# Flamingo gated cross-attention with a mixture of experts, one core: value projections, expert reads, last copies and the layout of the up results rearranged

### Which function is being tuned?

```python
# x [2,256,128], context [2,512,128], 16 heads of 8; FFN: 8 experts, 128 -> 512 -> 128, top 2
h = layernorm(x)
q, k, v = h @ Wq.T + bq, ctx @ Wk.T + bk, ctx @ Wv.T + bv       # split into heads
a = softmax(q k^T / sqrt(8)) v                                    # per batch and head
x = x + tanh(g_xattn) * (a @ Wo.T + bo)
h = layernorm(x)
rw = softmax(mean over tokens(h) @ Wr + br)                       # one routing per batch element
i, p = top2(rw); s = softmax(p)
out = sum over the two experts e of s_e * (gelu(h @ W1[e] + b1[e]) @ W2[e] + b2[e])
x = x + tanh(g_ffn) * (layernorm(out + h) * gamma + beta)
```

### Which lines change?

The value projection of batch element 0 goes ahead of the first transposes, that of element 1 from the first unit of the loop to the prologue; both copies of values go to the prologue as well, and the filler matmuls of the first two units become 2 and 2 (from none and 4). In the loop the two halves of the row scores are issued on either side of a bankB score. DVE reads both expert indices in one go and picks up both first-layer weights; it also takes over from ACT the second-layer weights' scaling (w2e), the last two copies of the attention output (oT), the last attnT copy and the last first-layer pick-up. The eight up results of a batch element lie in four banks, two to a bank, so none waits for a gelu of its own element.

```diff
             def gelu(b, n):
-                act.wait_ge(up_done, 2 * FT * b + n + 1)
...
+                act.wait_ge(up_done, 2 * FT * b + (n | 1) + 1)
+                if n % FT == 0:
                     act.wait_ge(w1e_ready, 6 * b + 3 * (n // FT + 1))
-                nc.scalar.activation(hid[:, b, n, :], upBank[n % 4][:, 0:S], ACT.Gelu,
+                nc.scalar.activation(hid[:, b, n, :], upBank[n // 2][:, (n % 2) * S:(n % 2 + 1) * S], ACT.Gelu,
...
             act_copy(kT[:, 0, :], T0b[:, 0:C]).then_inc(t0_read, 1)
+            v_copy(0)
             stack_copy(1)
+            v_copy(1)
             act.wait_ge(ld_rest, 16)
             nc.scalar.activation(tg[:, :], gates, ACT.Tanh).then_inc(tanh_ready, 1)
-            v_copy(0)
...
-                if i == 0:
-                    v_copy(1)
                 exps(i, 3)
...
-                if i == UNITS - 1:
-                    o_copy(("Oq", 6))
...
-            experts = load_experts(0)
-            o_copy(("Oq", 7))
-            gelu(0, 0)
-            gelu(0, 1)
-            attnT_copy(1)
-            pick_down(0, 0, experts)
...
+            for n in range(2 * FT):
+                gelu(0, n)
             h2T_copy(1)
-            gelu(0, 7)
-            experts = load_experts(1)
-            pick_up_last(experts)
             for n in range(2 * FT):
-                if n == 4:
-                    pick_down(1, 0, experts)
-                if n == 6:
-                    pick_down(1, 1, experts)
                 gelu(1, n)
...
+            def load_experts(b):
+
+                dve.wait_ge(idx_ready, b + 1)
+                for e in range(2):
+                    chosen_expert[b, e] = nc.vector.value_load(idx[0:1, b, e:e + 1], min_val=0, max_val=E - 1)
...
+            def pick_down(b, s):
+
+                dve.wait_ge(ld_w2, 16 * PIECES)
+                nc.vector.tensor_scalar(w2e[:, b, s, :], w2s[:, bass.ds(chosen_expert[b, s] * F, F)],
+                                        sc[:, b, 5 + s:6 + s], None, ALU.mult).then_inc(w2e_ready, 1)
+
+            def last_o_copy(n):
+
+                dve.wait_ge(pv_done, n + 1)
+                dve.wait_ge(t0_filled, uses_up_to(T0_ORDER, ("O", 2)))
+                nc.vector.tensor_copy(oT[:, n % 2, :], (bankV if n == 6 else lastV)[:, 0:S]).then_inc(oT_ready, 1)
+
+            def attnT_copy(b):
+
+                dve.wait_ge(t0_filled, uses_up_to(T0_ORDER, ("attnT", b)))
+                nc.vector.tensor_copy(attnT[:, b, :], T0[:, 0:S]).then_inc(t0_read, 1)
...
-                if i == 12:
-                    second_stats(0)
                 if EARLY.get(i) == ("router", 0):
                     route_logits(0)
                 if i + 1 < UNITS:
                     qB_copy(i + 1)
+                if i == 12:
+                    second_stats(0)
                 if EARLY.get(i) == ("router", 0):
                     route_index(0)
-                    pick_up(0, 0)
...
+                if i == 14:
+                    load_experts(0)
+                    pick_up(0, 0)
                 if i in LATE and LATE[i][0] == "O":
                     o_sums(LATE[i])
                     o_norm(LATE[i])
+            pick_up(0, 1)
             route_top(0)
-            pick_up(0, 1)
+            last_o_copy(6)
             o_sums(("Oq", 6))
             o_norm(("Oq", 6))
+            last_o_copy(7)
             route_shares(0)
+            pick_down(0, 0)
             o_sums(("Oq", 7))
             o_norm(("Oq", 7))
+            pick_down(0, 1)
+            attnT_copy(1)
+            pick_bias(0)
+            ffn_base(0)
             residual(1)
             second_stats(1)
             mean_and_variance(B + 1)
             variance_eps(B + 1)
-            pick_bias(0)
-            ffn_base(0)
             second_norm(1)
             route_logits(1)
             route_index(1)
+            load_experts(1)
             pick_up(1, 0)
+            pick_up(1, 1)
             route_top(1)
-            load_expert(1, 1)
             route_shares(1)
+            pick_down(1, 0)
+            pick_down(1, 1)
             pick_bias(1)
             ffn_base(1)
...
             def up(b, n):
...
+                if b == 0 and n == 6:
+                    pe.wait_ge(p_ready, CH * UNITS)
+                if b == 1:
+                    pe.wait_ge(hid_ready, (n | 1) + 1)
...
             context_project(1, kBank, 0, kp_done)
+            pe.wait_ge(ld_wvo, 16)
+            pe.wait_ge(kf_ready, 1)
+            context_project(0, vBank, 2 * D, vp_done)
             stack(0)
             scores_a(0, 0)
             scores_a(0, 1)
             stack(1)
-            pe.wait_ge(kf_ready, 1)
-            pe.wait_ge(ld_wvo, 16)
-            context_project(0, vBank, 2 * D, vp_done)
+            pe.wait_ge(kf_ready, 2)
+            context_project(1, vBank, 2 * D, vp_done)
             scores_a(1, 0)
...
-            pe.wait_ge(kf_ready, 2)
-            fill(4)
+            pe.wait_ge(vx_ready, 2)
+            fill(3)
             max_stack(0)
...
             for i in range(UNITS):
                 q, r = (i - 2) // 2, 2 * (i % 2)
+                if i + LEAD < UNITS:
+                    scores_a(i + LEAD, 0, (1,))
                 scores_b(i, 0)
                 if i + LEAD < UNITS:
-                    scores_a(i + LEAD, 0)
+                    scores_a(i + LEAD, 0, (0,))
...
-                if i == 0:
-                    context_project(1, vBank, 2 * D, vp_done)
-                if i == 1:
-                    pe.wait_ge(vx_ready, 2)
-                    fill(4)
+                if q < 0:
+                    fill(2)
...
-            up(0, 0)
             values(QUADS - 1, 0)
             values(QUADS - 1, 1)
             small(("Oq", 6))
             values(QUADS - 1, 2)
             values(QUADS - 1, 3)
+            up(0, 0)
             up(0, 1)
             small(("Oq", 7))
             up(0, 2)
             small(("attnT", 1))
             up(0, 3)
             small(("proj", 1))
-            for n in range(3):
+            for n in range(4, 2 * FT):
+                up(0, n)
+            for n in range(5):
                 down(0, n)
-                up(0, n + 4)
             add_base(0)
             small(("h2T", 1))
-            down(0, 3)
+            down(0, 5)
             small(("router", 1))
...
-            for n in range(FT + AHEAD):
+            for n in range(2 * FT):
                 up(1, n)
             for n in range(FT):
                 down(1, n)
-                if n + FT + AHEAD < 2 * FT:
-                    up(1, n + FT + AHEAD)
```

More of the change, by code:

```diff
@@ L38 @@
 GROUPS = UNITS // GROUP
-AHEAD = 4
 PIECES = 4
@@ L182, in build @@
         k_transposed, q_transposed = sem("k_transposed"), sem("q_transposed")
-        w1e_last = sem("w1e_last")
         x2_ready = sem("x2_ready")
@@ L473, in o_copy @@
                 before = O_ORDER.index(name) - 1
[L474 to L482, removed]
+                act.wait_ge(pv_done, 2 * n + 2)
+                if before >= 0:
+                    act.wait_ge(t0_filled, uses_up_to(T0_ORDER, O_ORDER[before]))
+                act_copy(oT[:, :, :], bankV[:, :].rearrange("p (n s) -> p n s", n=2)).then_inc(oT_ready, 1)
             def attnT_copy(b):
@@ L492, in h2T_copy @@
                                      accum_out=hsum[:, b:b + 1]).then_inc(t0_read, 1)
[L494 to L514, removed]
             def gelu(b, n):
-                act.wait_ge(up_done, 2 * FT * b + n + 1)
-                if b == 1 and n == FT:
-                    act.wait_ge(w1e_last, 2)
-                elif n % FT == 0:
+                act.wait_ge(up_done, 2 * FT * b + (n | 1) + 1)
+                if n % FT == 0:
                     act.wait_ge(w1e_ready, 6 * b + 3 * (n // FT + 1))
-                nc.scalar.activation(hid[:, b, n, :], upBank[n % 4][:, 0:S], ACT.Gelu,
+                nc.scalar.activation(hid[:, b, n, :], upBank[n // 2][:, (n % 2) * S:(n % 2 + 1) * S], ACT.Gelu,
                                      bias=b1e[:, b, n // FT, n % FT:n % FT + 1]).then_inc(hid_ready, 1)
@@ L782, in pick_up @@
                 dve.wait_ge(ld_col, 16)
-                load_expert(b, s)
                 e = chosen_expert[b, s]
@@ L939, in stack, with scores_a_head, scores_a @@
                                identb, t0_filled)
-            def scores_a(i, t):
+            def scores_a_head(i, t, j):
+                rows = slice(j * HB, (j + 1) * HB)
+                return nc.tensor.matmul(pairA[(PAIRS * i + t) % PAIRS][:, j, :], qT[rows, i, t * P:(t + 1) * P],
+                                        kT[rows, i, :], start=True, stop=True)
+            def scores_a(i, t, js=(1, 0)):
                 c = PAIRS * i + t
+                if js[0] == 0:
+                    return scores_a_head(i, t, 0).then_inc(a_filled, 1)
                 if c == 0:
@@ L954, in scores_a @@
                     pe.wait_ge(a_read, c - PAIRS + 1)
[L955 to L959, removed]
+                last = scores_a_head(i, t, 1)
```

(29 more changed lines are left out.)

### What does the profiler show before the change?

The page is one execution under the profiler, slowest core; times in us unless marked ns, Lnnn a source line. Parts: engine busy times, 40 slices in busy tenths (PEclk is TensorE's granted clock), DMA queues, the critical chain, the costliest instruction groups (busy, mean ns, idle before and its releaser), DMA issues.

```text
span 89.3 us, 2088 instructions
## 1 busy us (share of the span) xinstructions
PE 77.9 (87%) x697; PEld 42.1 (47%) x697; DVE 67.0 (75%) x165; ACT 56.2 (63%) x115; POOL 44.4 (50%) x116
## 2 busy tenths in 40 slices
PE   4959579978799999999999999779999998999920
PEld 1238455444244343533435343234334796989920
DVE  3388579997899999899998879964843382557681
ACT  0054445656977779587795788696964773399200
POOL 6670888857276775657744640437120060721340
PEclk9999999999999999999999999999999999999999
DMA  1887999576606237062298970000000000000001
GB/s 32 280 287 169 356 366 198 117 150 91 123 0 117 59 57 123 11 117 59 41 95 229 398 301 7 0 0 0 0 7 0 0 0 0 0 4 4 29 29 59
DMA packets 14090, 8.74 MB, mean 98 GB/s; under 512 B 11648, under 2 KB 12672, under 8 KB 14080
## 3 DMA queue, kind: packets, MB, share of 16 engines
q1 hardware_dynamic: 13504, 8.02, 36.8%
q10 hardware_dynamic: 576, 0.60, 2.0%
HBM read 5.60 MB, written 0.26 MB: 66 GB/s over the span
## 4 chain that ended last, share of the span: by engine, by line
PE 61%; DVE 15%; ACT 8%; issue 7%; DMA 3%; POOL 1%; POOLq 1%; DVEq 0%; ACTq 0%
PE bankV L994 12%; PE bankB L982 11%; PE T L906 8%; PE pairA L957 7%; PE pairA L1040 4%; DVE nmax L667 4%; ACT pr L465 3%; DMA xs<-x_in 3%; PE bankV L893 3%; PE pairA L994 2%; DVE stats L594 2%; PE bankB L1040 2%; PE pairA L1055 2%; ACT oT L427 2%; DVE h L610 2%
## 5 line engine op out<-in xcount | busy, mean ns | idle before, releaser
L465 ACT ACTIVATE pr<-bankB 128x512 f32<-128x512 f32 x64 | 35.0, 597 | 10.2 <-PE bankB L982 9.7
L667 DVE TENSOR_REDUCE nmax<-pairA 128x2 f32<-128x1024 f32 x32 | 38.3, 1222 | 2.8 <-PE pairA L957 2.1
L982 PE MATMUL bankB<-qB,kT 64*128 64x256 bf16 x128 | 21.0, 272 | 1.6 <-ACT pr L465 1.4
L994 PE MATMUL bankV<-pr,vx 128*9 128x256 f32 x224 | 17.3, 381 | 0.4 <-ACT oT L427 0.4
L957 PE MATMUL pairA<-kT,qT 64*128 64x512 bf16 x64 | 16.6, 379 | 0.8 <-ACT kT L427 0.8
L982 PEld LDWEIGHTS bankB<-qB,kT 64*128 64x128 bf16 x128 | 7.1, 94 | 11.8 <-issue 3.5
L321 POOL TENSOR_TENSOR rstd<-veps,half 128x2 f32<-128x2 f32 (+1 forms) x8 | 5.0, 629 | 13.3 <-DVE veps L605 8.2
L345 POOL CAST qst<-nmax 128x4 bf16<-128x4 f32 x14 | 2.8, 202 | 15.6 <-DVE nmax L667 15.6
L1040 PE MATMUL pairA<-h2T,w1e 128*128 128x256 f32 x24 | 6.7, 388 | 0.0
L994 PEld LDWEIGHTS bankV<-pr,vx 128*9 128x9 f32 x224 | 3.4, 88 | 6.1 <-issue 5.9
L522 ACT ACTIVATE pr<-pairA,b1e 128x256 f32<-128x256 f32 x12 | 5.2, 467 | 0.8 <-PE pairA L1040 0.8
(11 more groups left out here) (155 smaller groups left out, 132.3 us busy)
## 6 DMA issues: line engine op xcount, KB each, us to landing
w1s<-w_in SPq DMA_DIRECT2D x4, 512.0 KB, 6.2
w2s<-w_in SPq DMA_DIRECT2D x4, 512.0 KB, 5.5
cT<-ctx_in SPq DMA_DIRECT2D x2, 256.0 KB, 4.4
w<-w_in ACTq DMA_DIRECT2D x2, 128.0 KB, 3.0
xs<-x_in SPq DMA_DIRECT2D x1, 256.0 KB, 3.0
out_dram<-yo SPq DMA_DIRECT2D x4, 64.0 KB, 1.5
row<-rows_in ACTq DMA_DIRECT2D x1, 197.0 KB, 3.6
row<-rows_in ACTq DMA_DIRECT2D x1, 128.0 KB, 4.4
```

The lines of the kernel that those rows point to most:

```text
L465: nc.scalar.activation(pr[:, q % 2, (i % 2) * 2 + j, 2 * half_:2 * half_ + 2, :], bankB[k % 2][:, :].rearrange("p (t s) -> p t s", t=2), A ...
L667: nc.vector.reduce_max(nmax[:, i, t, :], pairA[c % PAIRS][:, :, :], axis=AX.X, negate=True).then_inc(a_read, 1)
L982: last = nc.tensor.matmul(bankB[c % 2][:, t * S:(t + 1) * S], kT[rows, i, kt * P:(kt + 1) * P], qB[rows, i % RING, :], start=True, stop=True)
L994: last = nc.tensor.matmul(bank[32 * n:32 * n + DK + 1, first:first + S], vx[:, b * KT + kt, 4 * quad + n, :], pr[:, q % 2, n, kt, :], star ...
```

### What were the times without the change?

| what | value |
|---|---|
| time, median of 3 runs | 91.71 us (90.84 to 92.26) |
| the profiled execution, its own time | 91.14 us |
| its span in the trace | 89.3 us |
| granted TensorE clock | 1.0 of full throughout |
| busy: PE, DVE, ACT, POOL | 77.9, 67.0, 56.2, 44.4 us |
| chain that ended last | PE 61%, DVE 15%, ACT 8%, issue 7%, DMA 3% |

### What was expected?

The prediction took DVE to bound the middle of the loop and a serial chain, on the engine given ACT's work, to bound the tail. About -0.7 us and +2.4 us gave +1.7 us, so 93.4 us, range 91.2 to 95.0.

### Faster or slower?

The edit cost 3.0% of the run time.

The changed kernel takes 94.47 us, median of 4 runs (93.99 to 95.44), beside 91.88 us for the kernel before with its run of the same call. That is 2.6 us more by the medians. The ratio is 1.030, 95% interval 1.018 to 1.043: the interval lies above 1, so the kernel is slower, but whether by more than 2% is not settled by these runs. The forecast was 93.4 us.

The account below looks back on a forecast made before the run.

Parts of the forecast that it names:

- The first units and the loop: First two units and loop: less filler, moved value copy and statistics, minus the value projection's cost, together about -0.7 us.
- The middle of the loop: Loop middle: bound by DVE's two row maxima and qB copy; split row scores should change nothing there.
- the statistics behind the qB copy: In the loop: moving the statistics behind the qB copy gives perhaps 0.15 us.
- the value projection ahead of the first transposes: Ahead of the first transposes: the value projection takes more than PE's idle time and costs about 0.25 us.
- The last copies on DVE: Tail up to the residual: scaling, routing shares and bias work queue on DVE, making the residual 1.4 us later.
- The scalings ahead of zT and the third norm of element 0: Second element's tail: a pick-up (0.5 us) and two scalings (1.0 us) on DVE delay the last pair's statistics about 1.0 us.
- the second read: Tail, element 1: the second expert index read on DVE adds 0.2 us.
- the second pick-up: Tail, element 1: another pick-up on DVE ahead of zT takes 0.5 us.
- the terms of the tail: Tail: residual 1.4 us later, last statistics 1.0 us later, second index read 0.2 us; carried on as about +2.4 us.
- its DVE term for element 1: Tail, element 1: last statistics delayed about 1.0 us by DVE's pick-up and scalings, plus 0.2 us for the second index read.

Follow-up runs that it names:

- the last kernel but one: The changed kernel with three down pairs ahead of the second norm's transposes, the last pick-up on ACT and the second index read behind route_top: 91.81 us, ratio 1.000.

### Why the forecast came out near the time, and where its reasons failed

The kernel went from 91.88 to 94.47 us, 3.0% slower (1.8 to 4.3%); 93.4 us was forecast, with 91.2 to 95.0 as range. The direction was right, and the loss was larger than forecast, 2.6 us by the medians where the forecast had 1.7. The main cause was not the one forecast.

- **Main cause.** Batch element 1 reached its first down matmul 2.95 us later after its attention residual (13.58 against 10.63 us). Three parts of it were told apart, of 0.7, 1.4 and 0.85 us. PE's program now had five pairs of down matmuls and the base ahead of the transposes of the second norm, whose input was ready 0.9 us before they ran (0.15 us before the change): 0.7 us. DVE read both expert indices, not one, ahead of the first pick-up, and then picked up both weights ahead of the routing shares: the shares came 1.4 us later after the h2T copy, 0.62 us for the read and 0.78 us for the pick-up. And PE, with less work left behind the norm and a longer wait ahead of it, idled for 1.85 us, after which the granted clock was 0.50, the 1.2 GHz level; with eight filler matmuls in the gap it stayed at 1.00, twelve up instructions took 2.86 us in place of 4.49, and 0.85 us came off the stretch from the residual to the end. Of these the clock's price is the least firm: it is read from one trace beside another, and the median with the fillers was only 0.30 us lower. With three pairs of downs ahead of the transposes, one read ahead of the first pick-up, the other behind the top-two step, and the last pick-up on ACT, the kernel took 91.81 us, ratio 1.000 (0.996 to 1.004), everything else of the change kept.
- **The first units and the loop, forecast -0.7 us: right in sum.** With this part alone the kernel took 91.30 us, ratio 0.988, and its loop ended 0.71 us earlier after the first transposes of k; in the changed kernel it ended 0.50 us earlier. The middle of the loop did not change, as forecast: from the third to the last qB copy 35.60 us before and 35.61 after. In its pieces it was not right: the statistics behind the qB copy were to give 0.15 us and gave nothing, as the next qB copy came 0.39 us sooner and the one behind it lost that again; the value projection ahead of the first transposes was to cost 0.25 us and cost nothing, as the transposes began 0.37 us after DVE's last cut of q, where they had begun 0.36 us after it; and a wait was missed, as the first half of the row scores of unit 2 now stands ahead of the first bankB score and holds it until a transposing DMA has landed, so in the changed kernel the first exponential came 6.66 us after the transposes, not 6.18.
- **The last copies on DVE, forecast +1.4 us to the residual: mis-sized, it was +0.58 us** from the last qB copy to the residual. This is read from the trace; no run took these copies back alone. A scaling took 0.49 us, as the forecast's 0.5 us had it, but the first mostly filled a wait: it ended at 69.11 us, 0.3 us behind the transposes that the next division needed, and the second ran while PE transposed. The Trainium skill, page "VectorE: DVE Perf Modes", section "The perf-mode tier table (the rule you actually need)", puts a float32 tensor_scalar from SBUF in the mode of double rate; the trace agrees in that twice the columns cost little more, 0.44 to 0.49 us for 512 columns where 256 columns of zT took 0.35.
- **The scalings ahead of zT and the third norm of element 0, forecast +1.0 us at the end: the reason failed.** "The freed ACT ends its gelus earlier, but PE still waits for the scaled weights" is the step. PE did not wait for them; it was busy with ups at half clock until after the weights were there, and DVE still idled 0.74 us ahead of the last statistics, where the forecast had the 0.46 us used up. With both scalings back on ACT the kernel took 95.09 us and its first down matmul came no earlier (13.63 against 13.58 us). With the clock kept and the shares early again, both scalings still on DVE, the stretch from the residual to the end was 16.29 us, against 16.31 before the change: they cost nothing. The queue on DVE showed only where the ups were fast and the shares late, as 0.38 us from the first down to the end (6.05 against 5.67 us, with the fillers).
- **What the forecast left out.** It had the second read at 0.2 us, which was 0.62, and it put the second pick-up at 0.5 us and did not ask what stood behind it, where it delayed the shares by 0.78 us. It took PE in this stage for an engine with slack: neither the order of its queue around the norm nor the clock behind an idle gap stood in the sum. Its sum also holds a slip: the terms of the tail, 1.4, 1.0 and 0.2 us, add up to 2.6 and not to the 2.4 that was carried on, so its own terms give +1.9 us and 93.6 us. From the first transposes to the end the trace has +3.0 us. Against the 1.9 of the terms the forecast had 0.8 us too much for the last copies, and too little by 0.7 for the queue, 0.85 for the clock, 0.2 for DVE's longer chain and 0.2 for the front. That the time lay in the forecast's range was luck in good part: its errors worked against each other, and its DVE term for element 1 (1.2 us) had nearly the size of DVE's true share (1.4 us) for another reason.

### What carries over to other kernels?

Where an engine runs its program strictly in order, moving other work from behind a serial step to ahead of it costs twice: the step waits for that work, and the wait behind the step is then empty. Read what is in the queue both at the moment the input of the step is ready and while its successors are awaited. When PE's gap ahead of a burst grows, look up the granted clock of the burst before pricing it, and when several engines end within a microsecond of one another, expect a repair of one to give back only the distance to the next.

### What did the hardware show that was not expected?

- In the changed kernel PE idled 1.85 us and its clock was 0.50 for about 3.3 us (twelve up instructions: 4.49 us). With the gap filled, or cut to 1.22 us or 0.96 us by the edits above, the same instructions ran at 1.00 and took 2.86 us. The mean clock of all four runs of the changed kernel was 0.981 or 0.982. The fall is not certain, though: with the scalings back on ACT and the gap still 1.85 us in the trace, three runs had a mean clock of 0.973 to 0.982 and one had 0.997.
- The prologue shows the same. In the trace of the last kernel but one (last pick-up on ACT) PE idled 2.03 us for the first load of the context, and the clock was 0.50 from 8 to 10 us; in the changed kernel the wait at that place was 1.63 us, with the fillers 1.52 us, and the clock stayed at 1.00.
- A granted clock of 1.00 did not always mean the full rate in the first microseconds: with the fillers the first four projections took 1.20 us, in the changed kernel 0.68 us, both at a clock shown as 1.00. The cause is open.
- Reading an expert index from SBUF into a register of DVE is dear where nothing hides it. For element 1 DVE idled 0.85 to 0.87 us between the index instruction and the first pick-up with one read, 1.49 us with two in a row, and 0.91 us around a single read between two pick-ups (0.29 us without it). Where DVE had to wait for POOL anyway, 0.67 us, the read added nothing.
- The eight ups of element 1 in four banks, none waiting for a gelu of its own element, took 3.7 us from the first to the last at full clock (80.68 to 84.40 with the fillers), no less than in the kernel before (77.81 to 81.52), where each of the last four stood behind a gelu that had to free its bank. Two results to a bank gained nothing measurable.
